# A ring of twelve buffers in the first block, the value bias spread at another place, and a last load in three pieces

### Which function is being tuned?

```python
x = x + xattn(layernorm(x), mask, ctx, ctx, Wq, bq, Wk, bk, Wv, bv)  # 2048 keys, the last 128 are projections of x
x = x + attn(layernorm(x), Wq, Wk, Wv, Wo, rms_w)                    # rotary, 16 heads with decay, rms_norm, Wo
x = x + ffn(layernorm(x), w_gate, w_up, w_down, ln_weight)

def weight_quant(w):                       # one scale from the mean of a whole weight matrix
    s = 1.0 / clip(mean(abs(w)), EPS, None)
    return clip(round(w * s), -1, 1) / s
def bit_linear(x, w):
    return einsum('bsh,oh->bso', activation_quant(x), weight_quant(w))
h = silu(bit_linear(x, w_gate)) * bit_linear(x, w_up)     # 4096 hidden features
return bit_linear(rms_norm(h, ln_weight), w_down)

# in xattn
V_new = einsum('bqe,fe->bqf', x, Wv) + bv
attn = softmax(Q @ K.T / sqrt(1024) + mask)
```

### What was edited?

The ring that serves the cross attention has 12 buffers instead of 11; it takes the 4 KB per partition at which the spread value bias `bvb` lay. The bias row `bv` is now loaded later, spread over the partitions by the same two matmuls just before the last four chunks of the value projection, into PSUM banks 4 and 5, and copied by ScalarE into `vnew`, in which VectorE then adds the values. The last load of the down weights (1 MB) comes as pieces of 1024, 512 and 512 columns instead of 1024 and 1024. All tables that order the loads, sums and roundings, and that divide them between ScalarE and VectorE, have new contents.

```diff
-LOADS = [12, 0, 13, 1, 3, 10, 2, 8, 14, 4, 5, 23, 6, 7, 15, 9, 21, 11, 20, 16, 22, 17, 28, 18, 19, 31, 29, 30, 24, 34, 25, 26, 37, 40, 27, 36, 42, 38, 35, 32, 39, 33, 45, 43, 44, 41, 46, 49, 47, 48, 50, 51, 52, 64, 53, 54, 55, 56, 57, 58, 60, 68, 62, 59, 61, 65, 70, 63, 67, 69, 66]
-
-R, RL, RX = 11, 8, 4
+LOADS = [1, 12, 10, 13, 0, 14, 4, 2, 3, 20, 6, 5, 23, 7, 15, 8, 11, 16, 9, 21, 22, 28, 18, 19, 29, 17, 31, 30, 24, 26, 34, 25, 27, 42, 33, 36, 45, 39, 35, 37, 38, 32, 40, 47, 41, 46, 44, 43, 50, 51, 49, 48, 52, 58, 54, 53, 55, 57, 56, 60, 64, 59, 61, 62, 65, 69, 70, 63, 66, 67, 68]
+
+R, RL, RX = 12, 8, 4
...
-GATE_BEFORE = [15, 17, 17, 18, 20, 21, 21, 22, 27, 27, 27, 27, 28, 28, 28, 29]
-UP_BEFORE = [38, 38, 39, 39, 40, 42, 42, 42, 42, 43, 43, 43, 43, 49, 49, 49]
-DOWN_BEFORE = [66, 68, 71, 71, 71, 71, 71, 71, 71, 71, 71, 71, 71, 71, 71, 71]
+GATE_BEFORE = [15, 17, 19, 19, 20, 22, 22, 23, 24, 26, 29, 29, 29, 29, 29, 29]
+UP_BEFORE = [40, 41, 42, 42, 42, 42, 42, 42, 43, 43, 43, 43, 46, 46, 47, 48]
+DOWN_BEFORE = [66, 66, 69, 71, 71, 71, 71, 71, 71, 71, 71, 71, 71, 71, 71, 71]
 
-ACT_SUMS = {'scores0': 2, 'keys02': 4, 'keys03': 7, 'scores1': 9, 'keys10': 11, 'keys11': 12, 'keys13': 13, 'scores3': 17, 'exp3': 28, 'lqT': 29, 'vtok': 32, 'residual': 37, 'tokens': 38, 'gated0': 39, 'gated1': 40, 'gated2': 42, 'gated3': 43, 'squared3': 44}
-ACT_ROUNDS = {'keys00': 1, 'scores2': 3, 'exp2': 7, 'keys21': 9, 'scores3': 19, 'own': 23, 'lkT': 24, 'lqT': 34, 'gated1': 35}
-DVE_SUMS = {'scores0': 1, 'keys00': 2, 'keys02': 3, 'merged0': 10, 'merged1': 11, 'keys21': 14, 'context': 19, 'lkT': 20, 'qrot': 21, 'vtok': 31, 'oT': 38, 'hidden0': 40, 'hidden1': 42, 'hidden2': 44, 'hqT': 45}
-DVE_TERNS = {'max2': 4, 'pt2': 6, 'keys20': 7, 'keys21': 8, 'keys22': 9, 'keys23': 12, 'merged2': 16, 'krot': 17, 'qrot': 24, 'asb': 26, 'oT': 29, 'products': 32, 'hqT': 34}
-MEAN_SUM = {'merged1': 0, 'tokens': 1, 'hqb': 2}
-MEAN_TAKE = {'max2': 0, 'rots': 1, 'hqT': 2}
-MEAN_MATMUL = {'weights20': 0, 'q3': 1, 'thq': 2}
+ACT_SUMS = {'exp0': 2, 'keys02': 3, 'keys03': 7, 'scores1': 10, 'keys13': 13, 'scores2': 16, 'keys22': 17, 'scores3': 26, 'own': 29, 'lqT': 30, 'vtok': 31, 'ssq': 32, 'output': 34, 'residual': 38, 'tokens': 39, 'gated0': 40, 'gated1': 41, 'gated2': 42, 'squared2': 43, 'gated3': 44, 'squared3': 47}
+ACT_ROUNDS = {'exp2': 7, 'keys20': 8, 'keys21': 12, 'keys23': 16, 'exp3': 18, 'own': 25, 'lkT': 27, 'lqT': 30, 'vtok': 31, 'ssq': 32, 'hidden': 34}
+DVE_SUMS = {'max0': 4, 'pt0': 5, 'merged0': 7, 'scores1': 9, 'keys11': 10, 'keys20': 11, 'keys23': 12, 'tokens': 20, 'rots': 25, 'vtok': 32, 'hidden0': 33, 'hidden2': 43, 'hqb': 46, 'hqT': 48}
+DVE_TERNS = {'max2': 3, 'keys20': 5, 'keys21': 7, 'keys22': 8, 'keys23': 13, 'scores3': 14, 'max3': 16, 'krot': 17, 'qrot': 26, 'oT': 29, 'products': 31, 'hidden0': 32, 'hqb': 34, 'hqT': 48}
+MEAN_SUM = {'merged1': 0, 'rots': 1, 'hqb': 2}
+MEAN_TAKE = {'max2': 0, 'krot': 1, 'hqb': 2}
+MEAN_MATMUL = {'weights20': 0, 'q4': 1, 'thq': 2}
...
-ROUNDED_ON_DVE = ((0, 3, 5, 7, 9, 11, 12, 13, 15), (0, 1, 2, 4, 6, 10, 14, 15), (0, 2, 3, 4, 5, 7, 9, 11, 13, 14))
-SUMMED_ON_DVE = ((1, 3, 4, 13, 14, 15), (0, 1, 4, 7, 8, 10, 12, 13, 14, 15), (8, 12, 14, 15))
+ROUNDED_ON_DVE = ((0, 1, 2, 3, 4, 6, 8, 9, 10, 12, 13), (0, 1, 2, 5, 6, 10), (0, 1, 2, 3, 7, 8, 9, 11, 14))
+SUMMED_ON_DVE = ((1, 5, 6, 7, 8, 11, 14), (0, 4, 6, 8, 9, 10, 13, 14, 15), (10, 13, 14, 15))
...
                         sp.dma_start(raw[n][:, 0:1024], wf[n][:, 0:1024]).then_inc(ffn_landed[n % NG], 16)
-                        sp.dma_start(raw[n][:, 1024:2048], wf[n][:, 1024:2048]).then_inc(tail_landed, 16)
+                        sp.dma_start(raw[n][:, 1024:1536], wf[n][:, 1024:1536]).then_inc(tail_landed, 16)
+                        sp.dma_start(raw[n][:, 1536:2048], wf[n][:, 1536:2048]).then_inc(last_landed, 16)
...
-            act.wait_ge(bvb_done, 1)
-            nc.scalar.copy(bvb[:], pair(2)).then_inc(bvb_taken, 1)
...
+                if b == KB - 1:
+                    act.wait_ge(bias_spread, 1)
+                    nc.scalar.copy(vnew[:], pair(4)).then_inc(bias_taken, 1)
...
-                        dve.wait_ge(tail_landed, 16)
+                        dve.wait_ge(last_landed, 16)
...
-                    nc.vector.scalar_tensor_tensor(vnew[:], pair(0), rstd[:, 0:1], bvb[:], ALU.mult, ALU.add).then_inc(vnew_done, 1)
+                    nc.vector.scalar_tensor_tensor(vnew[:], pair(0), rstd[:, 0:1], vnew[:], ALU.mult, ALU.add).then_inc(vnew_done, 1)
...
-            for h in range(2):
-                ins = nc.tensor.matmul(ps[:, 2 + h, :], ones[0:1, :], bvrow[:, 512 * h:512 * h + 512], start=True, stop=True)
-            ins.then_inc(bvb_done, 1)
...
+                if b == KB - 1:
+
+                    pe.wait_ge(ones_made, 1)
+                    pe.wait_ge(bv_landed, 16)
+                    for h in range(2):
+                        ins = nc.tensor.matmul(ps[:, 4 + h, :], ones[0:1, :], bvrow[:, 512 * h:512 * h + 512],
+                                               start=True, stop=True)
+                    ins.then_inc(bias_spread, 1)
```

More of the change, by code:

```diff
@@ L180, in build @@
         ring = [at(f"ring{s}", 128 + 4 * s if s < R else 112 + 4 * (s - R), [P, 1024], F32) for s in range(R + RX)]
-        bvb = at("bvb", 172, [P, E], F32)
         keysT = at("keysT", 204, [P, EB, 512], F32)
@@ L185, in build @@
         vnew = at("vnew", 188, [P, E], F32)
-        bvrow = at("bvrow", 184, [1, E], F32)
+        bvrow = at("bvrow", 188, [1, E], F32)
         stage = at("stage", 188, [P, E], F32)
@@ L261, in build @@
         bv_landed = sem("bv_landed")
-        bvb_done = sem("bvb_done")
-        bvb_taken = sem("bvb_taken")
+        bias_spread = sem("bias_spread")
+        bias_taken = sem("bias_taken")
         mask_landed = sem("mask_landed")
@@ L268, in build @@
         tail_landed = sem("tail_landed")
+        last_landed = sem("last_landed")
         out_landed = sem("out_landed")
@@ L504, in take_keys @@
                 ins.then_inc(keysT_act, 1)
-            act.dma_start(bvrow[:], bv.unsqueeze(0)).then_inc(bv_landed, 16)
             take_keys(0, 6)
@@ L544, in _ @@
                             act.dma_start(sc[:].rearrange("p b k -> p (b k)"), mask[1]).then_inc(mask_landed, 16)
+                        if BT * (b + 1) + j == VT:
+                            act.wait_ge(keys_transposed, 2 * VT + 2)
+                            act.dma_start(bvrow[:], bv.unsqueeze(0)).then_inc(bv_landed, 16)
                         weights_at(f"keys{b}{j}")
@@ L747, in _ @@
                 if b == KB - 1:
-                    dve.wait_ge(bvb_taken, 1)
+                    dve.wait_ge(bias_taken, 1)
                     dve.wait_ge(unit_used, UV[-1] + 1)
-                    nc.vector.scalar_tensor_tensor(vnew[:], pair(0), rstd[:, 0:1], bvb[:], ALU.mult, ALU.add).then_inc(vnew_done, 1)
+                    nc.vector.scalar_tensor_tensor(vnew[:], pair(0), rstd[:, 0:1], vnew[:], ALU.mult, ALU.add).then_inc(vnew_done, 1)
                 dve.wait_ge(pt_done, b + 1)
@@ L1070, in _ @@
             transpose_features(stage, 6, tq_done)
-            pe.wait_ge(ones_made, 1)
-            pe.wait_ge(bv_landed, 16)
-            for h in range(2):
-                ins = nc.tensor.matmul(ps[:, 2 + h, :], ones[0:1, :], bvrow[:, 512 * h:512 * h + 512], start=True, stop=True)
-            ins.then_inc(bvb_done, 1)
             pe.wait_ge(qT_act, 1)
@@ L1088, in _ @@
                     mean_at(f"weights{b}{c % 4}")
-                if b == 0:
-                    pe.wait_ge(bvb_taken, 1)
                 if b < KB - 1:
```

### Where does the old version spend its time?

One profiled execution on the slowest core, in us unless ns is written; L12 is line 12 of the kernel. 1 busy time (PEld: TensorE's weight loads), 2 busy tenths in 40 slices (PEclk: granted clock), 3 DMA queues, 4 the chain that ended last, 5 costly groups with the idle time before them and its releaser, 6 DMA issues.

```text
span 306.0 us, 2394 instructions; the slowest of 8 cores (301.1 to 306.0 us)
## 1 busy us (share of the span) xinstructions
PE 237.0 (77%) x844; PEld 113.1 (37%) x844; DVE 186.3 (61%) x219; ACT 136.5 (45%) x160; POOL 8.1 (3%) x17
## 2 busy tenths in 40 slices
PE   0798999999498958797974698489999889730274
PEld 0643544544255324442431242124744234320132
DVE  4200211482023689889698924579973895966994
ACT  1200610452484037460382600066906469875991
POOL 2000000000000000000001000000001400000000
PEclk9999998998779969798799598699689958955559
DMA  7999999999999998999999769999969999994001
GB/s 206 310 332 342 340 351 335 327 303 340 345 330 350 332 331 244 321 329 356 336 350 339 281 206 305 311 361 341 370 207 318 339 338 339 350 339 143 0 0 34
DMA packets 18045, 89.75 MB, mean 293 GB/s; under 512 B 2025, under 2 KB 2153, under 8 KB 12018
## 3 DMA queue, kind: packets, MB, share of 16 engines
q1 hardware_dynamic: 17648, 88.74, 87.0%
q10 hardware_dynamic: 386, 0.87, 0.9%
HBM read 89.34 MB, written 0.26 MB: 293 GB/s over the span
## 4 chain that ended last, share of the span: by engine, by line
DMA 46%; PE 35%; DVE 11%; issue 3%; ACT 2%; SPq 2%; DVEq 0%
DMA ffn_raw<-wf 24%; PE ps L944 13%; DMA ring<-wx 8%; DMA ring<-wl 7%; DMA ring<-ctx 7%; PE ps L989 5%; PE ps L1007 3%; PE ps L964 3%; PE ps L1249 3%; DVE w_pair L666 2%; PE ps L953 2%; DVE w L666 2%; PE ps L1125 2%; PE ps L1186 1%; ACT w L482 1%
## 5 line engine op out<-in xcount | busy, mean ns | idle before, releaser
L944 PE MATMUL ps<-ring,xT 128*128 128x512 f32 x152 | 81.3, 690 | 7.9 <-ACT xT L492 5.1
L944 PEld LDWEIGHTS ps<-ring,xT 128*128 128x128 f32 x152 | 32.6, 221 | 50.8 <-issue 39.2
L482 ACT ACTIVATE w<-ffn_raw,scalars 128x2048 int16<-128x2048 f32 x16 | 31.2, 1999 | 40.6 <-DVE scalars L651 40.6
L628 DVE TENSOR_REDUCE scalars<-ffn_raw 128x1 f32<-128x2048 f32 x17 | 38.3, 2280 | 16.4 <-DMA ffn_raw<-wf 16.2
L671 DVE TENSOR_SCALAR tern<-w 128x2048 fp8e4<-128x2048 int16 (+1 forms) x34 | 39.9, 1193 | 0.9
L462 ACT ACTIVATE junk<-ffn_raw 128x2048 fp8e4<-128x2048 f32 x16 | 30.6, 1911 | 20.1 <-DMA ffn_raw<-wf 19.8
L989 PE MATMUL ps<-keysT,qT 128*128 128x512 f32 x64 | 30.1, 627 | 0.0
L964 PE MATMUL ps<-ident,ring 128*128 128x128 f32 x120 | 18.7, 307 | 14.2 <-DMA ring<-ctx 11.9
L714 DVE COPY keysT<-ps 128x512 f32<-128x512 f32 x15 | 10.4, 690 | 29.8 <-PE ps L964 29.7
L499 ACT COPY keysT<-ps 128x512 f32<-128x512 f32 x15 | 8.8, 583 | 40.2 <-PE ps L964 40.1
L462 ACT ACTIVATE junk<-ffn_pair 128x2048 fp8e4<-128x2048 f32 x12 | 22.9, 1910 | 8.1 <-DMA ffn_pair<-wf 7.8
(11 more groups left out here) (163 smaller groups left out, 206.9 us busy)
## 6 DMA issues: line engine op xcount, KB each, us to landing
ffn_raw<-wf SPq DMA_DIRECT2D x33, 1024.0 KB, 16.6
ring<-wl SPq DMA_DIRECT2D x32, 512.0 KB, 9.1
ffn_pair<-wf SPq DMA_DIRECT2D x14, 1024.0 KB, 15.4
ring<-wx SPq DMA_DIRECT2D x24, 512.0 KB, 15.8
ring<-ctx SPq DMA_DIRECT2D x15, 512.0 KB, 14.1
ffn_raw<-wf SPq DMA_DIRECT2D x2, 512.0 KB, 24.2
x<-x_in SPq DMA_DIRECT2D x1, 512.0 KB, 3.5
sc<-mask SPq DMA_DIRECT2D x1, 512.0 KB, 13.0
```

The costliest lines, as they stand in the source:

```text
L482: nc.scalar.activation(w16_of(r), raw_of(r), ACT.Copy, scale=wscale[:, m:m + 1]).then_inc(round_act, 1)
L628: nc.vector.tensor_reduce(absacc[:, f:f + 1], raw[f], AX.X, ALU.add, apply_absolute_value=True).then_inc(abs_dve, 1)
L944: ins = nc.tensor.matmul(ps[:, b + h, :], lhs[:, c, :], ring[SLOT[units[c]]][:, 512 * h:512 * h + 512], start=(c == 0), stop=(stop and c = ...
```

### What were the times without the change?

| what | before |
|---|---|
| time, median of 3 runs | 307.31 us (305.15 to 307.32) |
| the profiled execution | 308.09 us, span 306.0 us on its slowest core |
| spans of the 8 cores | 301.1 to 306.0 us |
| TensorE matmuls busy | 237.0 us (77%) |
| VectorE busy | 186.3 us (61%) |
| ScalarE busy | 136.5 us (45%) |
| DMA | 89.75 MB, mean 293 GB/s |
| chain that ended last | DMA 46%, TensorE 35%, VectorE 11% |

### What was predicted before the run?

The prediction took the input stream to bound the kernel: 307.3 us less 0.5 (bias), 1 (buffer) and 0.5 (what is left of the xT wait) gives 305.3 us, range 300.5 to 309.5.

### Did it help?

Change in run time: +1.2%.

The changed kernel takes 309.95 us (median of 5 runs, 308.12 to 312.15), the kernel before 306.56 us beside it (305.15 to 307.32). The ratio is 1.0124, 95% interval 1.0078 to 1.017: slower, by 1.2%.

A forecast was written before the change was run, and what follows sets the result against it.

The forecast's parts named there:

- The code: Twelfth buffer, moved bias matmul and third piece of the last load: 1 us, 0.5 us and about nothing gained.
- the buffer: Ring of weights: the twelfth buffer adds 0.5 MB of look-ahead, 1.5 us at most where the stream pauses; counted as 1.
- the bias: Bias matmul, 1.9 us on the chain near 34 us, moves to the last block: a few tenths, counted as 0.5.
- The wait of ScalarE before the next layer's projections: After cross attention: removing ScalarE's late sum before xT gives up to 4.4 us, mostly given back; 0.5 us counted.
- The way to 310.5 us: Last softmax exponential waits longer than thought, the gap after attention grows by 4 us; no separate chance given.
- The step that failed: From the next layer's start to the end: no term for the new tables there; tail about nothing.
- VectorE's work in the tail: Tail: VectorE's rounding work keeps its size and its last sum still waits for the last byte; about nothing.
- The idle stretch of the stream: Largest idle DMA moment, behind the cross attention: shares 0.77 for 7 us and 0.69 for 8 us, 4.1 us lost.
- The premise of a stream that is full for most of the time: Whole kernel: held by its input stream, almost 90 MB at 320 to 350 GB/s, last load leaving the chain at 280.8 us.

### Why was the prediction wrong?

The forecast was 305.3 us, a little faster; the changed kernel takes 309.95 us. **The main cause is the new tables: the new order of loads and the new tables of sums and roundings, each of which costs time by itself.** The code of the change with all tables of before takes 304.78 us against 307.45 (ratio 0.9877); with the new order of loads added, all else the same, 309.12 us (1.0081); with all new tables 309.95 us (1.0124). So the order costs 4.3 us beside the old tables of the engines (1.4% by the medians, 2.0% by the ratios), and all tables together 5.2 us (1.7% or 2.5%); the code gives back 2 to 3 us. The order is not the cause alone: with the old order and the new tables of the engines the kernel takes 315.81 us, and there the new order saves 5.9 us.

**The code (foreseen 1.5 us faster: 1 for the buffer, 0.5 for the bias).** Right in direction, and probably too small: 2.7 us in the medians, but the interval of the ratio (0.9782 to 0.9971) holds 1.5 us as well. The kernel with the code alone lost less of the stream at 115 to 120 us (DMA share 0.81 against 0.72). Buffer, bias and third piece were not run apart, so how they divide the gain stays open.

**The wait of ScalarE before the next layer's projections (foreseen: most of 4.4 us given back by an exponential that waits for a sum).** The mechanism was right. The exponential of the last block was to run at 157 us; on the slowest core it ran at 160.06, with its maximum ready at 155.0, behind the sum of a unit that landed at 158 and not at 155 as estimated. With these sums moved behind it, in a kernel in which two weights of the next layer are loaded later as well, it ran 0.03 us after its maximum. The page "PSUM — Partial Sum Buffer" of the Trainium skill (section "Engine vs sequencer instructions") says the same of the engine: ScalarE's queue is strictly first in, first out. The trace of the changed kernel agrees: the exponential stood 5 us behind the sum. Its size was missed: xT, the transposed input of the next layer, was to be ready at about 171 us and came at 176.3 on the slowest core, where the next layer started at 176.4; in the mean of the cores it started at 173.6 (171.4 before).

**The way to 310.5 us.** The prediction named a longer wait of the exponential, with a gap in the stream that grows by 4 us, as the strongest way to a slower kernel, at 310.5 us. The time came out near that figure by luck: the wait was indeed longer, but the gap closed, and with the wait of the exponential undone (in a kernel that also loads two weights of the next layer behind the last units of the cross attention) the time was still 310.94 us.

**The step that failed: from the start of the next layer to the end.** I priced the new tables only up to there, and in the sum put all that they do behind it, the tail included, at nothing. By the times just given the tables cost 5.2 us with this code. Two places behind that start show where such time goes.

1. *The eight K weights of the next layer no longer fit before its start.* The ring has eight buffers for that layer. The old order loads its eight K weights ahead of every Q weight, so that all are under way before the first is used. The new one puts a Q weight among the first eight; the fifth K weight takes the buffer of the first and can only be issued when TensorE has used that one. On the slowest core of the changed kernel it was issued at 178.41 us and landed at 189.29, and TensorE stood idle 5.4 us. The best evidence is a kernel in which two weights of the next layer are loaded behind the last units of the cross attention, and ScalarE's sums of late units stand behind the last exponential. Its next layer started at 166.25 us on the same core, 10 us earlier (6.5 us in the mean): the load was issued at 168.26, took 18.3 us, and TensorE stood idle 9.95 us; the time was 310.94 us. With the code of the change and the new order the Q projection begins at 195.5 to 198.8 us in the mean of the cores, wherever the cross attention ended (164 to 172 us); with the old order it begins at 187.2 to 190.5. Much of this is caught up, since the Q weights have landed by then: between the two kernels that differ in the order alone, 10.6 us at the start of the Q projection (187.2 to 197.8) are 4.1 us at its last product (203.8 to 207.9), and 4.3 us in the time. Against the kernel before, all of it is caught up: there the last Q product starts at 206.4 us in the mean, in the changed kernel at 206.1. So this wait fits what the order takes from the faster code, and doesn't by itself say why the changed kernel is slower than the kernel before. The weight was not tried by moving it alone. What did not change the time is loading the two weights behind the last units of the cross attention alone (310.8 us), the old places of the gate units (309.61 us), and the cross attention that ends 7 us earlier (310.94 us).

2. *The end of the stream now follows the feed-forward.* The first gate product started at 244.3 us in the mean with the code alone, at 247.9 in the kernel before and at 249.3 in the changed one; on the latest core of each that is 246.8, 251.1 and 253.9. The last rounding of an up unit is now behind the first hidden block, and the last down loads wait for its room. I said of VectorE's work in the tail that it keeps its size, which is true, and didn't look at where the last up rounding stood. Before, it ended at 249.3 to 256.3 us, and the last load was issued 19 to 25 us ahead of its use: the stream was the limit. In the changed kernel it ended at 252.9 to 263.6 us, behind TensorE's first products, and the last piece was taken up 14.8 to 15.6 us after its issue. On three cores, the slowest among them, VectorE waited for a load there; on the other five it came from its own sums without a pause. Both follow the first hidden block, and so the pace of each core's TensorE: on all eight cores the last piece was taken up 27.6 to 29.6 us after the first gate product. With that the cores drift apart, 272.5 to 283.4 us against 275.6 to 280.9; the mean of the eight is 278.0 us and was 278.8, but the slowest counts. The spread is not that of a die with a lower clock: with the old places of the gate units, and like clocks on both dies, it was 273.4 to 284.0 us. In the profiles of the five kernels with the code of the change and the late rounding it is 5.3 to 12.7 us, in the five with the early rounding, the kernel before among them, 3.3 to 6.2. With the rounding put back, in the kernel with the early start of the next layer, the time was 309.34 us and not 310.94; the intervals of the two overlap, and on six of eight cores VectorE's own work then came last. So the late rounding is at most a part of the cost, and which of the other entries of the tables hold the rest stays open.

**The idle stretch of the stream as the measure of a gain.** The forecast began with it, and it misled. The stretch at 169 to 184 us closed (share 0.99), as hoped, while the time rose: in the mean of the cores the stream lost 3.0 us from 160 to 190 us before and 0.1 after, but 1.5 us from 190 to 210 us (0.1 before) and 2.0 from 260 to 275 us (0.2 before). The page "DMA: Bandwidth & Descriptors" of the Trainium skill (section "Specifications") puts the limit of a core at about 358 GB/s of HBM; full stretches here ran at 343 to 344 GB/s, near it, and single slices of 7.7 us in the profile of the kernel before reached 361 and 370, a little above it. The premise of a stream that is full for most of the time was sound.

### What carries over to other kernels?

An order of loads is to be read against the number of buffers: a unit that is needed late but stands among the first R of its stage pushes one of the needed units behind the first use, and its load then takes a whole queue (10.9 and 18.3 us here, with TensorE idle for 5.4 and 9.95 of them). Check the tables of a schedule at every stage up to the end, and ask for each load what frees its room and whether that event now comes later. Filling an idle stretch of DMA is worth something only if the idle time doesn't come back further on and no later wait ends on the same event as before. Time a change of code and a change of schedule apart, since here one gave 2 to 3 us and the other took about 5; and time the halves of a schedule apart and together, since here the same tables of the engines cost 11 us beside one order and 0.8 beside the other.

### What did the runs show that I had not expected?

The same tables cost 5.2 us in the code that they came with (309.95 us against 304.78) and 16.8 us in the code of the kernel before (324.27 us against 307.45): a schedule this tight isn't portable across one buffer and one moved copy.

A load of 512 KB took 10.9 us from issue to landing in one kernel and 18.3 us in another at the same place of the program, and the earlier start was eaten up by that. What was queued ahead of it is the likely reason; it was not measured.

The kernel before itself ran from 305.62 to 309.51 us in the 13 runs beside the last experiments, a band of 1.3%, as wide as most differences here; so a difference of one or two us between two medians says little. Cores with the same work ended up to 11 us apart in one execution of the changed kernel (297.7 to 308.8 us).
